# Last two half batches of a fused attention and mixture-of-experts kernel: projection moved into the attention, weight splits and routing work reordered

## The edit

Half batch 5 runs its routing 8 steps earlier, and its scatters begin 50 steps after its first step where they began at 66. Half batch 6 is projected in steps 22 and 23 of the last group: the sums of its first three quarters of heads are inverted through DRAM, those of the last group straight from the group's output tile (as half batch 7 already did), and divided rows are used in steps 16 and 19. ScalarE makes three `up_high` in group 14 and one in group 15, where it made four in each; VectorE makes two ups wholly by itself (`up_both`), and the others move behind the last group. Behind it the order of ScalarE, GpSimd and VectorE changes, and the last eight `up_low` stand behind the table, where four stood. The running sum over experts takes three doubling steps, and the rows are found with fewer operations.

```diff
-    return STEPS * (2 * h + 3) + 14
+    return STEPS * (2 * h + 3) + 14 - 8 * (h == INSIDE - 1)
...
+LAST_OP = STEPS - 2
+AFTER = [("op", 7, 0), ("op", 7, 1), ("xt", 6, 0), ("xt", 6, 1), ("sc", 6), ("rk", 6),
...
-    return order
+    return order + ([("op", INSIDE, c - LAST_OP)] if i == GROUPS - 1 and c >= LAST_OP else [])
...
# SyncE
+            def last_recips():
+
+                heads, cols = H - HPG, H * BLK // P
+                parts = heads * BLK // cols
+                for u in range(2):
+                    sp.wait_ge(o_stored[u], FREE + 16 * OUTS * (GROUPS - 1))
+                    sp.dma_start(sums_end[0:parts, u], dram["sums"][B - 1, u, 0:heads].rearrange("h (a s) -> (h a) s", s=cols)).then_inc(rt["sums_in"], 16)
+                sp.wait_ge(rt["recip_ready"], INSIDE + 1)
+                for u in range(2):
+                    sp.dma_start(dram["recips"][B - 1, u, 0:heads].rearrange("h (a s) -> (h a) s", s=cols), sums_end[0:parts, u]).then_inc(
+                        rt["recip_stored"], 16)
+                sp.wait_ge(rt["recip_stored"], 16 * (INSIDE + 2))
+                sp.wait_ge(rt["chosen_ready"], INSIDE)
+                sp.wait_ge(rt["ms_ready"], 2 * INSIDE)
+                for u in range(2):
+                    load_rc(INSIDE + u, heads)
+
+            def load_last_rows(h, recips):
+
+                sp.wait_ge(rt["last_recip_ready"], h - INSIDE + 1)
+                for head in range(HPG):
+                    at = (HPG + head) * DH
+                    sp.dma_start(rc(h)[at:at + DH, 1, :], recips[2 * DH * head + DH:2 * DH * (head + 1), :]).then_inc(
+                        last_rc_in[h - INSIDE], 16)
...
+                if i == GROUPS - 1:
+                    load_last_rows(INSIDE, wo[:].rearrange("p c d -> p (c d)"))
+                    change_rows(INSIDE)
+                    load_x(INSIDE + 1)
...
# ScalarE, in the attention and behind it
-                m = (STEPS * i + c - STEPS * (GROUPS - 2) - 14) // 2
-                if c % 2 == 0 and 0 <= m < 2 * KC:
+                m = (STEPS * i + c - STEPS * (GROUPS - 2) - 19) // 2
+                if c % 2 and 0 <= m < 2 * KC:
                     up_high(m)
-                m = (STEPS * i + c - STEPS * (GROUPS - 1) - 5) // 2
-                if c % 2 and 0 <= m < 2 * KC:
-                    if m == 0:
-                        act.wait_ge(pv_done[1], FREE + NU // 2 * (GROUPS - 1))
-                    up_high(2 * KC + m)
...
+            act.wait_ge(pv_done[1], FREE + NU // 2 * (GROUPS - 1))
+            for m in range(3 * KC, 4 * KC):
+                up_high(m)
             act.wait_ge(pv_done[0], FREE + NU // 2 * GROUPS)
-            for m in range(4 * KC, 6 * KC):
+            for m in range(4 * KC, 5 * KC):
                 up_high(m)
             for part in range(2):
                 take_z(a, part)
+            for part in range(2):
+                take_squares(a, part)
...
+            for m in range(5 * KC, 6 * KC):
+                up_high(m)
...
# GpSimd
+                    start = 50 if h == INSIDE - 1 else 66
+                    if start <= rel < start + 2 * NB:
+                        scatter(h, rel - start)
...
-            for m in range(5):
-                scatter(a - 1, m)
             take_rstd(a)
-            for m in range(5, 2 * NB):
-                scatter(a - 1, m)
-            pl.wait_ge(rt["rc_in"], 16 * (KC * 2 * B + HPG))
+            pl.wait_ge(last_rc_in[1], 16 * HPG)
             nc.gpsimd.iota(tile[:], pattern=[[1, TILES]], base=0, channel_multiplier=0,
                            allow_small_or_imprecise_dtypes=True).then_inc(rt["tile_ready"], 1)
+            take_rrms(a)
...
# VectorE
+            def recips_of_group(qb, out):
+
+                dve.wait_ge(o_used, FREE + 2 * (GROUPS - 1) + qb + 1)
+                if qb:
+                    dve.wait_ge(o_stored[0], FREE + 16 * OUTS * GROUPS)
+                else:
+                    dve.wait_ge(rt["wog_ready"], B)
+                nc.vector.reciprocal(out, out_sb[qb][:]).then_inc(rt["last_recip_ready"], 1)
...
+            def up_both(m):
 
                 e, kc = SPLIT_ORDER[m // KC], m % KC
-                dve.wait_ge(rt["wh_ready"], m + 1)
+                nc.vector.tensor_scalar(halved["wuh"][:, e, kc], w["u"][:, e, kc], scol[:, kc:kc + 1], None, ALU.mult).then_inc(rt["wh_own"], 1)
+                dve.wait_ge(rt["wh_own"], kc + 1)
...
-                if i == GROUPS - 1 and c == 7:
-                    take_recips(INSIDE + 1, INSIDE, 12)
-                m = (STEPS * i + c - STEPS * (GROUPS - 2) - 19) // 2
-                if c % 2 and 0 <= m < 2 * KC:
-                    up_low(m)
-                m = (STEPS * i + c - STEPS * (GROUPS - 1) - 8) // 2
-                if c % 2 == 0 and 0 <= m < 2 * KC:
-                    up_low(2 * KC + m)
+                if i == GROUPS - 1:
+                    if c in (1, 3, 5, 7):
+                        up_low(c // 2)
+                    if c == 6:
+                        take_last_recips()
+                    if c == 9 or c == 10:
+                        if c == 9:
+                            dve.wait_ge(pv_done[1], FREE + NU // 2 * (GROUPS - 1))
+                            dve.wait_ge(rt["w_in"], 16 * E // 2)
+                        up_both(2 * KC + c - 9)
+                    if c == 12:
+                        recips_of_group(0, wo[:].rearrange("p c d -> p (c d)"))
+                    if c == 16 or c == 19:
+                        divide(INSIDE, c // 19)
+                    if c >= LAST_OP:
+                        add_x(INSIDE, c - LAST_OP)
...
+            recips_of_group(1, out_sb[0][:])
             for part in range(2):
                 take_stats(a, part)
             aggregate(a)
-            divide(b, 1)
-            for m in range(4 * KC, 5 * KC):
-                up_low(m)
+            for kc in range(KC):
+                divide(b, kc)
             minus_mean(a)
+            up_low(3 * KC)
             add_x(b, 0)
-            for part in range(2):
-                modulate(a, part, 0)
-                modulate(a, part, 1)
+            modulate(a, 0, 0)
+            modulate(a, 0, 1)
             add_x(b, 1)
+            modulate(a, 1, 0)
+            modulate(a, 1, 1)
             for part in range(2):
                 take_stats(b, part)
             aggregate(b)
+            up_low(3 * KC + 1)
+            minus_mean(b)
             find_best(a)
             choose(a)
-            minus_mean(b)
-            up_low(5 * KC)
-            for part in range(2):
-                modulate(b, part, 0)
-                modulate(b, part, 1)
+            modulate(b, 0, 0)
+            modulate(b, 0, 1)
             take_slots(a)
             positions(a)
+            modulate(b, 1, 0)
+            modulate(b, 1, 1)
             scale_gap(a)
             columns(a)
-            find_best(b)
-            choose(b)
             for part in range(2):
                 take_product(a, part)
             for part in range(2):
                 add_base(a, part)
-            up_low(5 * KC + 1)
+            for part in range(2):
+                take_product(b, part)
+            find_best(b)
+            choose(b)
+            for part in range(2):
+                add_base(b, part)
             take_slots(b)
             positions(b)
             scale_gap(b)
             columns(b)
             nc.vector.tensor_copy(fill_at[:], keep["place"][:]).then_inc(rt["filled"], 1)
-            for part in range(2):
-                take_product(b, part)
-            for part in range(2):
-                add_base(b, part)
 
             dve.wait_ge(rt["tile_ready"], 1)
             then(nc.vector.tensor_scalar(ntile[:], keep["expert"][:], -float(REGION), float(P - 1), ALU.mult, ALU.add))
@@ -1528,24 +1568,24 @@
             then(nc.vector.tensor_scalar(whole[:], whole[:], P.bit_length() - 1, None, ALU.logical_shift_right))
             then(nc.vector.tensor_copy(ntile[:], whole[:]))
 
-            then(nc.vector.tensor_copy(ends[:, 0:1], ntile[:, 0:1]))
-            for e in range(1, E):
-                then(nc.vector.tensor_tensor(ends[:, e:e + 1], ends[:, e - 1:e], ntile[:, e:e + 1], ALU.add))
+            nc.vector.tensor_scalar(skip[:], ntile[:], -float(P), float(REGION), ALU.mult, ALU.add)
+            sums_of, shift_by = (ntile, ends), 1
+            while shift_by < E:
+                nc.vector.tensor_copy(sums_of[1][:, 0:shift_by], sums_of[0][:, 0:shift_by])
+                then(nc.vector.tensor_tensor(sums_of[1][:, shift_by:], sums_of[0][:, shift_by:], sums_of[0][:, :E - shift_by], ALU.add))
+                sums_of, shift_by = sums_of[::-1], 2 * shift_by
             every_end = ends[:].unsqueeze(1).broadcast_to([P, TILES, E])
             every_tile = tile[:].unsqueeze(2).broadcast_to([P, TILES, E])
             then(nc.vector.tensor_tensor(past[:], every_tile, every_end, ALU.is_ge))
-            then(nc.vector.tensor_tensor(begin[:], past[:], every_end, ALU.mult))
```

(114 more changed lines are left out.)

## What the kernel has to compute

```python
# x: [4, 1024, 256] f32; 16 heads of 16; 8 experts, hidden size 512, top 2
x = L0_attn_x
mod = (_silu(L0_c) @ L0_wmod).reshape(B, 6, 1, -1)
sa, ca, ga, sb, cb, gb = (mod[:, k] for k in range(6))
ga, gb = (sign(g) * maximum(abs(g), 0.25) for g in (ga, gb))
h = layernorm(x) * (1 + ca) + sa
q, k, v = heads(h @ wq.T), heads(h @ wk.T), heads(h @ wv.T)
attn = softmax(where(causal, q @ k.T / 4, -inf))
x = x + ga * (merge(attn @ v) @ wo.T)
h = layernorm(x) * (1 + cb) + sb
xn = h * rsqrt(mean(h * h) + 1e-6) * scale
weights, idx = softmax(top_k(xn @ w_router.T, 2))
u, gate = split(expert_up[idx](xn))            # 256 -> 2 * 512
out = sum(weights * expert_down[idx](u * silu(gate)))
return x + gb * (out + h)
```

## Baseline

| what | value |
|---|---|
| median of 3 runs | 1128.76 us (1126.45 to 1130.81) |
| the profiled execution | 1127.69 us |
| its span | 1125.7 us |
| busy: TensorE, VectorE, ScalarE, GpSimd | 88%, 69%, 51%, 39% |
| granted TensorE clock, mean | 0.953 |
| first expert matmul | 754.07 us |

### Profiler output for the unedited kernel

The page is one execution under the profiler, slowest core; times in us unless marked ns, Lnnn a source line. Parts: engine busy times, 40 slices in busy tenths (PEclk is TensorE's granted clock), DMA queues, the critical chain, the costliest instruction groups (busy, mean ns, idle before and its releaser), DMA issues. The chain is left out here.

```text
span 1125.7 us, 20490 instructions
## 1 busy us (share of the span) xinstructions
PE 986.2 (88%) x5994; PEld 569.8 (51%) x5995; DVE 780.4 (69%) x2460; ACT 570.7 (51%) x938; POOL 436.4 (39%) x568
## 2 busy tenths in 40 slices
PE   4898999998999999999999877318999999999995
PEld 2454433333333333333332323317888888888884
DVE  3657688886898889988889854665555555555552
ACT  1454466664766667666576794434333333333331
POOL 1332232222225334253342445433555555555553
PEclk9999999998999999999999988558999999999998
DMA  4396295444257453664534407432444444444443
GB/s 152 123 231 159 95 156 89 68 65 110 38 112 142 61 131 73 112 142 64 136 65 151 178 27 250 198 111 52 80 80 79 83 80 82 80 81 80 81 78 51
DMA packets 85692, 118.96 MB, mean 106 GB/s; under 512 B 16017, under 2 KB 60566, under 8 KB 83958
## 3 DMA queue, kind: packets, MB, share of 16 engines
q1 hardware_dynamic: 68918, 91.03, 35.0%
q0 software_dynamic: 16704, 27.08, 13.6%
HBM read 77.02 MB, written 39.53 MB: 104 GB/s over the span
## 5 line engine op out<-in xcount | busy, mean ns | idle before, releaser
L808 ACT ACTIVATE att_prob<-att_ps 128x384 f32<-128x384 f32 (+2 forms) x384 | 303.0, 812 | 169.5 <-PE att_ps L729 166.9
L609 PE MATMUL att_ps<-att_ks,att_qs 96*128 96x512 bf16 (+3 forms) x768 | 247.3, 334 | 31.8 <-DVE att_negmax L1126 17.9
L1124 DVE CUSTOM_DVE_ANT_0 att_masked<-att_ps,mask 128x128 bf16<-128x128 f32 (+3 forms) x512 | 236.2, 482 | 17.2 <-PE att_ps L609 16.3
L729 PE MATMUL att_ps<-att_qs,att_ks 98*128 98x512 bf16 (+3 forms) x768 | 238.9, 333 | 10.0 <-ACT att_prob L808 8.2
L1002 POOL TENSOR_SCALAR_AFFINE_SELECT att_prob<-att_prob 128x256 f32<-128x256 f32 x256 | 109.2, 427 | 333.7 <-ACT att_prob L808 332.3
L609 PEld LDWEIGHTS att_ps<-att_ks,att_qs 96*128 96x128 bf16 x768 | 75.1, 98 | 248.2 <-issue 65.7
L1126 DVE TENSOR_REDUCE att_negmax<-att_ps 128x1 f32<-128x512 f32 x256 | 175.5, 686 | 28.6 <-PE att_ps L609 24.2
L706 PE MATMUL att_ps<-att_prob,att_vs 128*32 128x512 f32 (+3 forms) x1536 | 168.5, 512 | 1.4 <-POOL att_prob L1002 1.1
L1736 POOL DMA_INDIRECT exp_gb<-batch_gates,exp_batch x71 | 70.0, 986 | 164.2 <-DVE exp_y L1753 90.7
L1727 POOL DMA_INDIRECT out<-exp_y,exp_token x71 | 112.6, 1586 | 28.9 <-issue 21.4
L1770 DVE TENSOR_TENSOR exp_h<-exp_h,exp_ps 128x512 f32<-128x512 f32 x71 | 48.9, 688 | 104.9 <-PE exp_ps L1649 104.9
(11 more groups left out here) (193 smaller groups left out, 1505.0 us busy)
## 6 DMA issues: line engine op xcount, KB each, us to landing
att_qs<-q_parts SPq DMA_DIRECT2D x96, 128.0 KB, 4.6
att_ks<-k_parts SPq DMA_DIRECT2D x96, 128.0 KB, 7.2
exp_x<-x_by_expert SPq DMA_DIRECT2D x71, 129.0 KB, 2.1
wu<-in_wu SPq DMA_DIRECT2D x8, 1024.0 KB, 7.5
q_parts<-prj_parts SPq DMA_DIRECT2D x16, 384.0 KB, 2.5
k_parts<-prj_parts SPq DMA_DIRECT2D x16, 384.0 KB, 2.6
prj_x<-in_x SPq DMA_DIRECT2D x8, 512.0 KB, 5.3
rte_x<-in_x SPq DMA_DIRECT2D x8, 512.0 KB, 5.0
```

Of the source, the lines that this page charges most:

```text
L609: return nc.tensor.matmul(ps[:, bank, 0:n], qs[g][0:PRODUCTS * DH, head, qt * P:(qt + 1) * P], ks[g][0:PRODUCTS * DH, head, k0:k0 + n], st ...
L729: ins = nc.tensor.matmul(ps[:, bank, at:at + width], ks[g][0:ROWS, head, kt * P:(kt + 1) * P], qs[g][0:ROWS, head, q0:q0 + width], start=T ...
L808: nc.scalar.activation(prob[s % 2][:, head, 0:n], ps[:, ST + 2 * (c % 2):ST + 2 * (c % 2) + 2, :].rearrange("p a n -> p (a n)")[:, 0:n], A ...
L1124: return nc.vector.tensor_tensor_reduce(masked[v][:, 0:n], ps[:, bank, 0:n], keep["mask"][:, BLK - n:], -1.0, -MASKED, ALU.add, ALU.min, out)
```

## On the chip

About level: a run takes 0.47% more time than it did.

The changed kernel took 1135.26 us (median of 6 runs, 1132.34 to 1138.14), the kernel before in the same series 1129.39 us. The ratio is 1.0047, 95% interval 1.0032 to 1.0062: slower by 5.3 us, where 4.5 us less had been forecast.

What follows compares the result with a forecast made beforehand. ScalarE was taken to bind inside the last two groups (busy 18.03 of 20 us), a chain of dependent small steps behind them. Savings of 2 us in the groups, 1.5 behind, 1 from queueing: 4.5 less, 1124.3 us, range 1118 to 1129.5.

Steps and rivals of the forecast that it cites:

- Four `up_high` less on ScalarE shorten the groups by about 3.5 us: In the last two attention groups: four `up_high` of 1.07 us removed from ScalarE, 4.3 us, about 3.5 shortening the groups.
- The projection in steps 22 and 23 delays the last output by 1.5 to 2 us: Last group, TensorE: half batch 6's projection, 5.38 us, partly fills idle time; 1.5 to 2 us delay the last output.
- The strongest way to the other side: Late rows of 6 hold TensorE, projection of 7 at half clock; 3 us lost at each, 1131 us; slower 0.10.
- 1 us for less queueing of transfers: A term of the sum: less queueing of transfers saves 1 us more.
- The first scatter of 6 about 1 us nearer to the group's end: Behind the last group: half batch 6's first scatter about 1 us nearer to the group's end than its 719.46 us.
- Half batch 7's last division, forecast 2 to 3 us earlier: Behind the last group: half batch 7's divided rows some 2 to 3 us earlier than 697.56 us, mostly not passed on.
- The sixteen scatters keep their length: Behind the last group: sixteen scatters in a row follow the first scatter of 6 and keep their length.
- Behind the group the sum counted 1.5 us: From behind the last attention group to the first expert matmul: 1.5 us saved, a term of the sum.
- VectorE too ends only about 1 us earlier: Behind the group: table starts some 4 us earlier, about 1 us shorter, but eight `up_low` follow; VectorE ends about 1 us earlier.

## Looking back

### Why the prediction was wrong

**The main cause.** Half batch 6 was projected in steps 22 and 23 of the last group, in TensorE's program order ahead of the last score tile. With this alone moved back behind the group, and all else of the change kept, the kernel took 1122.78 us, 0.42% less than the kernel before (ratio 0.9958, interval 0.9946 to 0.9970), where the whole change made it 0.47% slower (1.0047). The projection's place thus costs 10.0 us ((1.0047 - 0.9958) x 1129 us) and turns a gain of some 5 us into a loss of 5. With the scatters of half batch 5 also back behind the group it costs 7.2 us (1.0010 with the projection inside, 0.9946 without). In the changed kernel TensorE stood 3.35 us for the division and then projected 3.63 us before it formed the last scores; ScalarE stood 6.65 us. From the end of ScalarE's run of four exponentials (steps 18 to 21) to the attention's last output it was 14.2 us, and 5.0 us with the projection behind the group; before the change it was 4.1. The Trainium skill, "PSUM — Partial Sum Buffer", section "Engine vs sequencer instructions", has matmuls start and complete in program order; the trace agrees, as the last scores (688.07 us) came after the projection though nothing of theirs was missing.

**Step by step.**

- "Four `up_high` less on ScalarE shorten the groups by about 3.5 us": right in kind, the size only roughly known. ScalarE was 4.2 us ahead at the end of step 21 (678.09 against 682.25 us), but in the profiled executions of the six variants of the changed kernel, in which ScalarE has the same work up to there, it was 1.1 to 4.1 us ahead, in the mean of all seven 2.4 us, against one execution of the kernel before.
- "The projection in steps 22 and 23 delays the last output by 1.5 to 2 us": this step failed. It was taken as work that partly fills idle time, while it stood with a late input in TensorE's queue, ahead of scores that were ready. Moving it out brought the last output forward by 7.6 us, by 9.2 us counted from the end of step 21 on ScalarE. Also, the first eight matmuls took 3.63 us, since the granted clock was 0.50 (1.2 GHz) between 682 and 688 us after TensorE had mostly waited; all sixteen took 3.69 us when they followed the attention's work directly.
- The strongest way to the other side, as forecast with a chance of 0.10 for slower, was this very wait, put at 3 us, and 3 us more for half batch 7's projection at half the clock; it gave 1131 us. The wait was 3.35 us, so the mechanism was named. The other 3 us did not come: half batch 7's projection took 6.01 us instead of 5.38. What was missing was the projection's own 3.63 us, in full, and the masks.
- The scatters of half batch 5, moved ahead of the last masks, were not in the sum at all. Six masks waited for the eighth scatter, and TensorE 2.36 us for them. The transfers of the division's rows also ran beside the scatters: from their start to the division it was 8.0 us, and 5.2 us with the scatters moved back alone. The division then began 3.3 us earlier and the kernel took 1129.69 us (ratio 1.0010). With the projection also moved back it took 1122.27 us (0.9946), hardly less than with the projection alone, so the scatters hurt mainly by making the projection late.
- "1 us for less queueing of transfers": wrong in sign where it mattered. The windows of both kernels, the changed one first (busy us of TensorE, its weight loads, VectorE, ScalarE and GpSimd, then granted clock, DMA share and GB/s):

```profile
676.00:682.00 6.00, 2.77 (x22) 0.53 (x14) 0.69 (x1) 2.58 (x5) 4.27 (x9) 0.93 0.92 293
```

```profile
676.00:682.00 6.00, 5.60 (x36) 1.37 (x36) 0.55 (x1) 4.83 (x7) 1.82 (x5) 0.83 0.38 97
```

  The DMA engines were 0.92 busy where they had been 0.38, in just the stretch where the rows had to arrive; in the next six microseconds they were 0.50 busy where they had been 0.94. With the rows of the last four heads loaded early instead, ahead of the store of the group's output, the kernel took 1133.55 us (1.0042): the division then waited for that store. So the price of the rows' wait by itself is not shown.
- "The first scatter of 6 about 1 us nearer to the group's end": it came 2.6 us nearer (30.5 instead of 33.1 us). Half batch 7's last division, forecast 2 to 3 us earlier, came 4.0 us earlier, counted from the last output (7.3 instead of 11.2 us).
- "The sixteen scatters keep their length": wrong, 26.0 instead of 23.9 us. Eight `up_low` now ran beside the last five, and three of those took 2.0 us instead of 0.96. With the ups held back until the scatters were through, the last six took 0.96 us each. The longer scatters took back 2.1 of the 2.6 us. Behind the group the sum counted 1.5 us, though its terms name about 1; from the last output to the first expert matmul 0.9 us came of it (66.8 instead of 67.7 us).
- "VectorE too ends only about 1 us earlier": it ended 2.9 us earlier, counted from the last output, but this was no term that counted. In the changed kernel VectorE ended at 749.22 us, 9.9 us before the first expert matmul; in the run that held the ups back it ended only 3.4 us before it. The scatters set the end of the part in both kernels, as far as these distances tell: from the end of the last scatter to the first expert matmul it was 10.7 us before and 10.3 us after.

**What stays open.** From the first expert matmul to the end the profiled execution took 373.7 us, 371.6 us before. Part of it is the clock: it was full again 17.5 us after the first expert matmul instead of 16.0, and 1.5 us at half the clock instead of the full one are 0.75 us of work, by estimate. The rest, 1.3 us, was not followed. Why three of five scatters were long in one run and one of five in another, beside the same ups, is not settled either, nor how the 10.0 us divide between the wait for the rows and the projection itself.

### What to carry to other kernels

Before work for a later stage is placed into an in-order engine's queue, ask not only how long it is but what stands behind it: all that is ready behind it can have to wait for its input and then for its full duration, here 3.35 and 3.63 us. A "free" place near the end of a stage deserves most doubt: here 5.4 us of work placed there cost 10.0 us, and the transfers that fed it ran beside the scatters that had been moved to the same place. And when two engines have nearly the same end, check which one the next stage follows: here VectorE had over 6 us to spare and GpSimd none, so ups moved behind the table were free on VectorE, but made the scatters beside them 2.1 us longer.

### What the runs showed of the hardware

- Most issues of an indirect DMA on GpSimd took 0.96 us, and some took 1.99 to 2.02 us when a 128x1024 float32 `scalar_tensor_tensor` ran beside it on VectorE (1.2 us each); one to three of the last five were hit in each of six executions, the first of the five always, and none in the one execution with the ups held back. The Trainium skill, "SBUF — State Buffer", section "Who interferes with whom", describes the port pair that the two engines share as an exclusive lock, which a VectorE instruction with two SBUF inputs takes against GpSimd instructions that read SBUF. The longer issues fit such a lock, but that only some are hit does not follow from it, and no run here shows the port itself.
- A semaphore that GpSimd's queue raised by itself behind a scatter came over 7 us before that scatter began (741.93 against 749.21 us); one raised by a small fill came at the scatters' end (746.05, ups from 746.20 us).
- The same four loads of rows took 7.1 to 8.0 us from their first issue to the division that waited for them in four executions with eight scatters of GpSimd beside or just ahead of them, and 5.2 and 5.7 us in two executions without.
